# Feature copies as 127 rows and 1 row, with other places for sums and couplings at the group ends

**Profile.** One profiled execution on the slowest core, in us unless ns is written; L12 is line 12 of the kernel. 1 busy time (PEld: TensorE's weight loads), 2 busy tenths in 40 slices (PEclk: granted clock), 3 DMA queues, 4 the chain that ended last, 5 costly groups with the idle time before them and its releaser, 6 DMA issues.

```text
span 545.4 us, 14347 instructions
## 1 busy us (share of the span) xinstructions
PE 464.2 (85%) x5907; PEld 320.7 (59%) x5907; DVE 361.9 (66%) x880; ACT 210.7 (39%) x441; POOL 59.9 (11%) x88
## 2 busy tenths in 40 slices
PE   7989779789979889898978679786578799999996
PEld 3555444347922229695634345564267676799995
DVE  0469997799759997556338958992682547224574
ACT  1136812336585425415444434341033452334410
POOL 0010021104106000020000000010002210100012
PEclk9999998989988999998789889898768989999998
DMA  8999000000020000006666654544000440000001
GB/s 256 429 415 209 2 1 2 0 1 1 2 79 1 0 1 2 1 1 168 164 176 166 183 164 126 141 120 157 2 4 5 158 154 1 1 1 1 2 1 43
DMA packets 14624, 45.56 MB, mean 84 GB/s; under 512 B 3600, under 2 KB 6288, under 8 KB 13664
## 3 DMA queue, kind: packets, MB, share of 16 engines
q1 hardware_dynamic: 14560, 44.65, 26.4%
HBM read 25.17 MB, written 0.59 MB: 47 GB/s over the span
## 4 chain that ended last, share of the span: by engine, by line
PE 48%; DVE 30%; issue 10%; ACT 5%; DMA 2%; SPq 2%; POOL 1%; DVEq 1%; ACTq 0%; POOLq 0%
PE ps L658 6%; PE ps L1086 5%; PE ps L643 5%; PE ps L683 4%; PE ps L788 4%; DVE regA L1925 3%; PE ps L1098 3%; DVE regA L1905 2%; PE ps L1051 2%; DMA regA<-in_patches 2%; SPq L320 2%; PE ps L805 2%; DVE HA L1537 2%; DVE lower L1991 2%; PE ps L950 2%
## 5 line engine op out<-in xcount | busy, mean ns | idle before, releaser
L1925 DVE TENSOR_TENSOR regA<-regW 128x768 f32<-128x768 f32 x48 | 45.5, 955 | 18.6 <-DMA regW<-regW 17.9
L788 PE MATMUL ps<-regW 128*128 128x384 f32 x96 | 45.4, 581 | 2.1 <-DVE hscs L1941 1.3
L1905 DVE COPY_PREDICATED regA<-ball,ps 128x768 f32<-128x768 int32 x45 | 40.6, 1002 | 4.5 <-ACT ball L1259 4.5
L1285 ACT ACTIVATE regW<-ps 128x384 f32<-128x384 f32 x48 | 23.6, 492 | 50.6 <-PE ps L788 34.9
L805 PEld LDWEIGHTS ps<-regA 128*32 128x32 f32 x1152 | 19.0, 117 | 26.1 <-DVE regA L1925 20.0
L2149 DVE TENSOR_TENSOR regA<-ps,regA 128x512 f32<-128x512 f32 x16 | 11.1, 692 | 34.2 <-ACT regA L1422 34.2
L1495 POOL TENSOR_TENSOR rstd<-rstd,mhalf 128x1 f32<-128x1 f32 x36 | 21.1, 585 | 111.2 <-DVE rstd L1837 90.7
L805 PE MATMUL ps<-regA 128*32 128x65 f32 x1152 | 23.1, 233 | 11.9 <-DVE regA L1925 11.8
L723 PE MATMUL ps<-ohs,regA 128*128 128x384 bf16 x96 | 25.9, 354 | 7.7 <-DVE regA L1905 1.4
L683 PE MATMUL ps<-ball,regW 128*128 x256 | 30.8, 280 | 1.0 <-DVE ball L1910 0.6
L1228 ACT ACTIVATE ball<-ps 128x128 f32 x80 | 22.2, 278 | 24.5 <-PE ps L683 15.9
(11 more groups left out here) (322 smaller groups left out, 940.1 us busy)
## 6 DMA issues: line engine op xcount, KB each, us to landing
regW<-regW SPq DMA_DIRECT2D x48, 192.0 KB
regW<-regW SPq DMA_DIRECT2D x48, 189.0 KB
regW<-in_w SPq DMA_DIRECT2D x3, 2048.0 KB, 8.7
regW<-in_wd SPq DMA_DIRECT2D x1, 4096.0 KB, 18.8
regW<-in_wu SPq DMA_DIRECT2D x1, 4096.0 KB, 29.0
regA<-in_tab SPq DMA_DIRECT2D x2, 1024.0 KB, 18.5
regA<-in_patches SPq DMA_DIRECT2D x1, 1296.0 KB, 10.0
regW<-in_qkw SPq DMA_DIRECT2D x1, 1024.0 KB, 5.2
```

The lines of the kernel that those rows point to most:

```text
L788: post(nc.tensor.matmul(unit_at(n, 0, 384), w_heads[:, i % 2 * NH + i // 2, :], xT[:, a * 128:b * 128], start=True, stop=True), "unit_ps")
L1285: nc.scalar.activation(h[:, 0:384], unit_at(n, 0, 384), ACT.Relu).then_inc(S["relu_done"], 1)
L1905: post(nc.vector.copy_predicated(dst, m.unsqueeze(1).to_broadcast([128, 2, 384]), src), "tab_used")
L1925: post(nc.vector.tensor_tensor(featT[:, r % 6, :, :, 0 if side else 33:32 if side else 65], a, b, ALU.mult), "feat_done")
```

**Starting point.**

- median of 3 runs: 553.3 us (546.86 to 554.02)
- the profiled execution: 547.23 us, span 545.4 us
- PE busy: 464.2 us (85%)
- DVE busy: 361.9 us (66%)
- ACT busy: 210.7 us (39%)
- mean granted TensorE clock: 0.938 of full speed
- feature products on DVE (L1925, 48 of them): 45.5 us, after 18.6 us of idle time, 17.9 of it ended by a DMA

**Computes.**

```python
def _dpfp(x):
    x = jnp.concatenate([jax.nn.relu(x), jax.nn.relu(-x)], axis=-1)
    x = jnp.concatenate([x * jnp.roll(x, i, axis=-1) for i in range(1, N_ROLL + 1)], axis=-1)
    return x / x.sum(-1, keepdims=True)
...
q = _dpfp(q)
k = _dpfp(k)
denom_acc = jnp.cumsum(k, axis=0)
denominator = jnp.einsum('lbhd,lbhd->lbh', denom_acc, q)[..., None]
def step(W, inp):
    qt, kt, vt, bt = inp
    v_old = jnp.einsum('bhd,bhde->bhe', kt, W)
    delta = bt * (vt - v_old)
    W = W + jnp.einsum('bhd,bhe->bhde', kt, delta)
    out = jnp.einsum('bhd,bhde->bhe', qt, W)
    return (W, out)
```

**Modification.** The rows of a slot's projection are put in another order by the packed weights, so that the partner of row p is row p + 1, and that of the last row is row 32. Three transfers a slot (64, 63 and 1 rows) become two (127 rows and 1 row), and the product waits for 32 instead of 48 counts. Of the experts' weights, w1 is now loaded after the last output products, as is w3. The couplings of the halves of groups 0 and 1 are done in two parts of 12 at the last two slots of the next group, in place of three of 8; the sums of q of a finished group are handled one slot later on VectorE; after the last slot some couplings, sums, solve rows and norms change places.

```diff
--- before.py
+++ after.py
@@ -356,12 +356,10 @@
                     if k >= RING:
                         sp.wait_ge(S["feat_done"], k - RING + 1)
                     sp.wait_ge(S["relu_done"], 2 * k + 2)
-                    load(dst[HD:2 * HD, :], src[0:HD, :], name)
-                    load(dst[0:HD - 1, :], src[1:HD, :], name)
-                    load(dst[HD - 1:HD, :], src[2 * HD - 2:2 * HD - 1, :], name)
-                sp.wait_ge(S["feat_done"], SLOTS)
+                    load(dst[0:127, :], src[1:128, :], name)
+                    load(dst[127:128, :], src[32:33, :], name)
+                sp.wait_ge(S["o_ps"], 2 * NT)
                 load(w1, A["w1"], "in_ffn2")
-                sp.wait_ge(S["e_ps"], NT)
                 load(w3, A["w3"], "in_ffn2")
                 sp.wait_ge(S["y_ps"], NT)
                 load(w2, A["w2"], "in_ffn2")
@@ -999,16 +997,13 @@
                 output_step(g, i)
                 if g == 2 and i < 3:
                     couple_rows(0, 8 * i, 8 * i + 8)
-                if g == 1 and i >= 13:
-                    couple_halves(0, 8 * (i - 13), 8 * (i - 13) + 8)
-                if g == 2 and i >= 14:
-                    couple_halves(1, 8 * (i - 14), 8 * (i - 14) + 8)
+                if g and i >= 14:
+                    couple_halves(g - 1, 12 * (i - 14), 12 * (i - 14) + 12)
             query_sums(2, 1)
-            couple_halves(1, 16, 24)
             gram(2, NH - 1)
+            query_sums_T(2, 1)
+            couple_rows(1, 0, 8)
             outputs_T(2)
-            couple_rows(1, 0, 8)
-            query_sums_T(2, 1)
             couple_rows(1, 8, 16)
             values(2, 0)
             couple_rows(1, 16, 24)
@@ -1267,7 +1262,7 @@
             rows_out(0)
             post(nc.scalar.activation(HB[:, 0:NT, :], HB[:, 0:NT, :], ACT.Copy, scale=2.0), "twice_ready")
             act.wait_ge(S["in_heads"], 16)
-            wrapped = w_heads[:, :, 2 * HD - 2:2 * HD]
+            wrapped = w_heads[:, :, 32:65]
             nc.scalar.activation(wrapped, wrapped, ACT.Copy, scale=-1.0).then_inc(S["edges_ready"], 1)
             if stop == 3:
                 return
@@ -1370,8 +1365,8 @@
                     outputs_T(c)
                 if g == 1 and i == 15:
                     copy_pairs(0)
+            copy_pairs(1)
             copy_sums(2, 1)
-            copy_pairs(1)
             copy_gram(2, NH - 1)
             outputs_T(2)
             delta_of(3)
@@ -1916,7 +1911,7 @@
             def product(k):
 
                 r, side = divmod(k, 2)
-                dve.wait_ge(S[f"turned{k % RING}"], 48 * (k // RING + 1))
+                dve.wait_ge(S[f"turned{k % RING}"], 32 * (k // RING + 1))
                 if r >= 6:
                     dve.wait_ge(S["gram_ps"], r - 5)
                     if side == 0:
@@ -2045,12 +2040,11 @@
             own(nc.vector.memset(inverse_rows, 0.0))
             for g in range(3):
                 for i in range(2 * NH):
-                    if g and i == 0:
-                        query_sums(g - 1, 1)
                     if i == 10:
                         query_sums(g, 0)
                     product(g * 2 * NH + i)
-                    if g and i == 0:
+                    if g and i == 1:
+                        query_sums(g - 1, 1)
                         group_scales(g - 1)
                     if g == 2 and i == 2:
                         couple_halves(0)
@@ -2079,21 +2073,22 @@
                             add_projected(c - 1)
                         if c and k == 1:
                             norm_affine(c - 1)
-            couple_halves(1)
             query_sums(2, 1)
             group_scales(2)
             decayed_gram(2)
             to_lanes(2)
-            solve_rows(1, 5)
+            solve_rows(1, 3)
+            couple_halves(1)
             scaled_values(2, 0)
             scaled_values(2, 1)
+            solve_rows(3, 5)
+            add_projected(2)
             solve_rows(5, 8)
-            add_projected(2)
             causal_scores(2)
+            norm_affine(2)
             solve_rows(8, 10)
-            norm_affine(2)
+            last_norm(2)
             solve_rows(10, 12)
-            last_norm(2)
             outputs(3)
             solve_rows(12, 15)
             columns_from_lanes(2)
@@ -2211,7 +2206,7 @@
     o["tab"] = tab.transpose(1, 3, 0, 2).reshape(E0, -1)
     w = a["L1_attn_W_qkvb"].reshape(NH, 3 * HD + 1, 128)
     q = np.arange(HD)
-    turns = np.concatenate([q, np.roll(q, -2)])
+    turns = np.concatenate([q[0::2], q[:1], q[1::2], q[1:]])
     o["qkw"] = np.concatenate([w[:, i * HD + turns].reshape(NH * 2 * HD, 128) for i in range(2)], axis=0).T
     o["vbw"] = np.concatenate([w[:, 2 * HD:3 * HD].reshape(NH * HD, 128), w[:, 3 * HD]], axis=0).T
     o["wo"] = a["L1_attn_W_o"].T.reshape(4, 128, 128).transpose(1, 0, 2).reshape(128, -1)
```

**Predicted.** The prediction took the feature stage to be bound by each slot's 127-row copy on one DMA engine: 553 us, less 126 for the present stage, plus 792 (48 slots at 16.5 us), gives 1,219 us, range 1,050 to 1,450.

**Effect.** Slower: a run takes 110.4% more time than it did.

| | before | after |
|---|---|---|
| median | 551.93 us (4 runs, 546.86 to 554.02) | 1159.22 us (4 runs, 1158.89 to 1161.14) |
| ratio after to before | | 2.104, 95% interval 2.089 to 2.119 |
| span of the profiled execution | 545.4 us | 1159.3 us |

Ratios are taken from fast runs alone, and of the four runs with copies of 64, 63 and 1 rows further down, one (548.86 us) counts as slow and stays out of its ratio.

What follows compares the result with a forecast made beforehand.

Steps and rivals of the forecast that it cites:

- That the engines are not taken in turn: Feature stage: every slot's 127-row copy would use the same DMA engine, so 48 slots take 653 to 1,052 us.
- the time of one copy: Feature stage: 127 rows on one engine take 13.6 us at 28.7 GB/s to 21.9 at 17.8; 16.5 us a slot taken.
- What was called a few us: Moved couplings, sums and weight loads: worth a few us, lost beside the slow copies.
- The other side of the forecast: Feature-stage copies: 127 rows spread over all engines, up to 0.635 us saved a slot, about 543 us; faster 0.06, within 2% 0.06.

**Why the prediction was right.**

The kernel went from 551.93 to 1159.22 us (2.104 times, 2.089 to 2.119); 1,219 us were forecast, between 1,050 and 1,450.

**The main cause: the copy of 127 rows runs on a single DMA engine, so the same bytes, which took 2.5 us a slot, take 15.48 us.** The forecast read this from the kernel before. Its three copies a slot left 57 small packets, which come out if 64 rows end with 16 completions, 63 rows with 9, and a single row is cut into 16 pieces with 16 completions. So the number of engines divides the number of rows, and 127 is a prime. (A slot is the q or the k of one head in one group of tokens, 48 in all; a small packet is one under 512 B.) After the change there are 33 small packets a slot, with one completion for the 127 rows, and the rate in the stage is 25 to 27 GB/s. The products wait 627.9 us for their copies, where 17.9 stood, and the last of them starts 623.2 us later than before; that is the loss. With the two copies alone put into the kernel before, it took 1163.88 us.

Kernels that differ only in how the rows are cut into copies (two of them with a third copy) show that it is the divisor:

| rows per copy | engines of the large copy | time between products | kernel |
|---|---|---|---|
| 127, 1 | 1 | 15.48 us | 1159.22 us |
| 122, 5, 1 | 2 | 7.59 us | 781.11 us |
| 126, 2 | 14 | 2.42 us | 539.47 us |
| 64, 63, 1 | 16 and 9 | 2.47 us | 542.3 us |

(The times between products are the distance of the first and the last, over 47.) The cuts 127, 1 and 126, 2 differ by one row of 3,072 bytes, put into the other copy, with the same bytes in all, the same number of copies and the same shift by one partition: 620 us. With two engines the period is half of that with one; with 14 it is back at that of the kernel before (2.48 us), and the copies no longer set the pace alone, as only 16 of the 48 products then waited for one, 16.0 us in all. The Trainium skill, "DMA: Bandwidth & Descriptors" (section on why a DMA increments its semaphore by 16 and not by 1), states the rule, the largest count up to 16 that divides the slowest dimension (of a size other than 1) of both sides, with 127 partitions on one engine as its example. The counts of 1, 2, 14 and 16 here agree with it, and so does the 9 of the 63 rows.

**That the engines are not taken in turn.** The forecast let every slot's copy queue on the same engine. If the 48 copies had gone to different engines, several slots could have overlapped, as there are five buffers. They did not: the products are 15.48 us apart, and the rows of all slots run one after another, a new one every 0.122 us. Nor does the queue itself hold copies back until the one ahead has ended: 15 of the 16 pieces of a slot's single row ran at once beside the 127 rows (at 307.32 to 307.47 us in one slot), and only the sixteenth came after them (at 321.91 us). The other engines were free; the rows of each slot stood behind those of the slot before on the busy one.

**The term that was mis-sized: the time of one copy.** 16.5 us were taken, from bounds of 13.6 and 21.9; 15.48 were measured, that is (390,144 + 192 bytes, the sixteenth of the single row)/15.48 = 25.2 GB/s on one engine. The 16.5 was chosen between the bounds and not worked out, so that it came within 7% is in part luck. The upper bound took 17.8 GB/s for one engine, the stage's rate before, spread over 16 engines that were 65% busy. The packets bear that rate out for many engines at work and not for one alone: a row lasted 0.179 us on the mean in the feature stage of the kernel before, and 0.126 us in the kernel after. Why rows last longer in company was not tried. Over 48 slots the 1.02 us make 49 of the 60 us by which the forecast lay too high; most of the rest is what follows the last product, which is 9.3 us shorter than before. The forecast's range, 1,050 to 1,450 us, also lies some 30 us below what its bounds add up to, 1,080 to 1,479; the time measured lies within both.

**What was called a few us.** The moved sums, couplings and weight loads were called worth a few us and left out of the sum. With the 127 rows cut into 64 and 63 and all the rest of the change kept, the new row order too, the kernel took 542.3 us, 0.981 of before (0.972 to 0.990): about 10 us gained. Beside the slow copies only 4.7 us show: with the two copies alone in the kernel before it took 1163.88 us, with the whole change 1159.22. Which part earns the 10 us was not tried.

**The other side of the forecast**, that the large copy spreads over all engines and the kernel takes about 543 us, is near what the cut into 126 and 2 rows gives, where 14 engines share the large copy: 539.47 us. The nearness is no support for its reason, which was one issue less: most of the gain was there with three copies too (542.3 us), and that one issue less saves time isn't shown, as the times of those two kernels overlap.

**What to carry to other kernels.**

Choose the row count of a transfer by its divisors: 126 + 2 rows and 127 + 1 rows are the same bytes in the same number of transfers, 539.47 and 1159.22 us. Count the small packets of a transfer in the profile, since here they told how many engines it used; and read a DMA digit of 0 beside a steady rate of some 25 GB/s as one engine that never rests, not as an idle DMA.

**What the runs showed of the hardware that was not expected.**

An issue on the queue isn't a fixed price. In the kernel after it took at least 0.618 us, but up to 15.17 us with copies waiting for the one engine, and 26.46 us passed from the end of the last issue in the chain to the landing. With the large copy on two engines, a slot every 7.59 us, an issue took up to 7.01 us; with 16 and 9 engines at most 1.38. That the longest issue follows the time of a copy fits a queue that is held until the engine has room; the trace does not name what it waits for. So a queue that shows as busy issuing need not be short of issuing speed. The five buffers gave no overlap of the large copies, since one engine set the pace.

TensorE's clock fell with its work. The stretches' columns are us, busy time of the engines (instructions), granted clock, DMA share and GB/s, in the kernel after:

```profile
200.00:240.00 40.00, 37.25 (x283) 31.27 (x282) 27.70 (x67) 13.85 (x43) 2.90 (x6) 1.00 0.01 1
265.00:993.00 728.00, 139.55 (x2318) 83.48 (x2318) 86.01 (x165) 53.06 (x128) 3.10 (x6) 0.56 0.07 26
1010.00:1159.00 149.00, 132.01 (x1802) 117.12 (x1791) 75.13 (x236) 50.40 (x117) 16.89 (x29) 0.92 0.12 48
```

Ahead of the stage the granted clock is 1.00, the level of 2.4 GHz; in the stage, where TensorE is busy for 139.55 of 728 us, the mean is 0.56, so mostly the level of 1.2 GHz; after it 0.92. TensorE's busy time rose by 43 us with the same 5,907 matmuls; the 96 projections of the slots, for one, took 739 ns each on the mean where 581 stood. The kernel does not seem to pay for it: the products stay 15.48 us apart, the time of their copies, and what follows the last of them is 9.3 us shorter than before. The mean DMA share of 0.07 in the same row is little more than one engine of 16 (0.0625).
